# A graph kernel whose four-head attention layers are done in one pass over the gathered rows, with a softmax by chunks

## The diff under test

The four-head layers' lookup, scatter, strips and aggregation give way to one pass (`fused_*`). The table of rows that is gathered gets four more columns, the source's terms (`ROWS` = 260). Per chunk of 20 tiles (CH = 20, 22 chunks, five groups of KF = 4 tiles): TensorE turns the choosing matrices round and multiplies them with a window of 128 destinations' terms, loaded by one small DMA a tile; VectorE adds the term in the row; the scores are turned into 84 rows (4 heads x 21 cells, one of them empty) of 128 edges; scans over flags that are made once give maxima and sums within tiles, a scan on one partition links the tiles, and what earlier chunks added to the node that goes on across the border is scaled by a ratio. The rows of chunk c-1 are weighed, multiplied and added between the steps of chunk c. Products are now added by single tiles, 128 columns wide, in the eight-head layer's aggregation too. The digits of the source numbers, which only the lookup used, are no longer made, and seven kinds of flags are written to DRAM once.

```diff
-ACOLS = N + W2
-SUMS = 4 * (N + P)
+ACOLS = N + P
+ROWS = D + H1
+RING = J * K
+KF = 4
+JF = RING // KF
+CH = RING // 2
+GC = CH // KF
+NC = T // CH
+RF = (CH + 1) * H1
+KINDS = 7
...
-            w = m.acc[:, :, bass.ds(first[2 * b], W2)]
-            dve.tensor_tensor(w, w, m.banks[b][:, :].rearrange("p (f c) -> p f c", f=2), ALU.add
-                              ).then_inc(a.added.sem, 1)
-            dve.wait_ge(a.added.sem, ba + 4 * g + b + 1)
+            for i in range(2):
+                w = m.acc[:, :, bass.ds(first[2 * b + i], P)]
+                bank = m.banks[b][:, i * 2 * P:(i + 1) * 2 * P].rearrange("p (f c) -> p f c", f=2)
+                dve.tensor_tensor(w, w, bank, ALU.add).then_inc(a.added.sem, 1)
+                dve.wait_ge(a.added.sem, ba + 8 * g + 2 * b + i + 1)
...
-                pe.wait_ge(a.added.sem, ba - 4 + 4 * g + b + 1)
-                for f in range(2):
-                    for i in range(2):
-                        k = 2 * b + i
-                        last = pe.matmul(m.banks[b][:, f * W2:(f + 1) * W2], m.rows[:, j * K + k, f * P:(f + 1) * P],
-                                         a.sel[j][:, k, :], start=i == 0, stop=i == 1)
+                pe.wait_ge(a.added.sem, ba - 8 + 8 * g + 2 * b + 2)
+                for i in range(2):
+                    k = 2 * b + i
+                    for f in range(2):
+                        last = pe.matmul(m.banks[b][:, (2 * i + f) * P:(2 * i + f + 1) * P],
+                                         m.rows[:, j * K + k, f * P:(f + 1) * P], a.sel[j][:, k, :],
+                                         start=True, stop=True)
...
+def place_fused(m):
...
+    f.attention = m.banks[3][:, 0:2 * RF].rearrange("p (b h t) -> p b h t", b=2, h=H1)
+    pitch = wide + 1
+    f.tops = m.banks[3][0:1, 2 * RF:2 * RF + 2 * pitch]
+    f.top_sums = m.banks[3][0:1, 2 * RF + 2 * pitch:2 * RF + 4 * pitch]
+    f.pitch, f.wide = pitch, wide
+    f.first, f.second = (m.banks[7][0:RF, i * P:(i + 1) * P] for i in range(2))
+    f.turning = m.banks[4][:, :].rearrange("p (k e) -> p k e", e=P)
+    f.reached = m.banks[5][:, 0:KF * H1].rearrange("p (k h) -> p k h", k=KF)
+    link = m.banks[6]
+    f.x = link[0:RF, 0:P]
+    f.rows = link[0:1, 128:128 + 2 * RF]
+    f.cols, f.sum_cols = link[0:RF, 296:298], link[0:RF, 298:300]
+    f.total_back = link[:, 300:300 + RF]
+    f.grown_back = link[:, 384:384 + RF]
+    f.factor = link[:, 468:470]
...
+def fused_pool(m, pool, layer, tables):
+    f = m.fz
+    m.n.sync.wait(pool, tables)
+    for g in range(T // KF):
+        if g >= JF:
+            pool.wait_ge(f.on_product, PRODUCT0 + T * layer + (g - JF) * KF + KF)
+        for k in range(KF):
+            t = g * KF + k
+            pool.indirect_dma_start(out=m.rows[:, t % RING, :], out_offset=None, in_=m.row_table[:, :],
+                                    in_offset=bass.IndirectOffsetOnAxis(ap=m.src_i[:, t:t + 1], axis=0)
+                                    ).then_inc(f.landed[g % JF], 16)
+def fused_sync(m, sp, layer):
+    f = m.fz
+    label = f"H{layer - 1} tables" if layer else "D tables"
+    m.n.sync.wait(sp, label)
+    f.begun.receive(sp)
     with sp.Fori(0, IT) as it:
-        for j in range(J):
-            sp.wait_ge(s.chosen, it * J + j + G * i + 1)
-            sp.dma_start(s.digits[:, j, :], m.digit_rows[0:1, bass.ds((it * J + j) * K * P, K * P)]
-                         .to_broadcast([P, K * P])).then_inc(s.digits_in[j], 16)
-    st.scattered.receive(sp, 16 * NL)
-    st.fill_in.send(sp.dma_start(st.arrays[H1][3].rearrange("p h c -> p (h c)"),
-                                 m.at_starts.rearrange("(s c) h -> s (c h)", s=NS)), 16)
-
-
-def terms_scalar(m, act, i):
-
-    s = m.lk
-    if not i:
-        act.sem_inc(s.chosen, J)
-    with act.Fori(0, IT) as it:
-        for j in range(J):
-            g = it * J + j + G * i
-            act.wait_ge(s.digits_in[j], 16 * (it + IT * i + 1))
-            act.wait_ge(s.found, g + 1)
-            act.activation(s.one_high[:, j, :], s.digits[0:NP, j, :], ACT.Abs, scale=-1.0, bias=s.place
-                           ).then_inc(s.told, 1)
-            act.wait_ge(s.told, g + 1)
-            act.activation(s.one_high[:, j, :], s.one_high[:, j, :], ACT.Relu, scale=-1.0, bias=1.0
-                           ).then_inc(s.chosen, 1)
-
-
-def terms_tensor(m, pe, i):
-    s = m.lk
-    if not i:
-        pe.sem_inc(s.found, J)
-    terms = m.terms[:, 0].rearrange("p l h -> p (l h)")
-    width = NL * H1
-    with pe.Fori(0, IT) as it:
-        for j in range(J):
-            g = it * J + j + G * i
-            pe.wait_ge(s.chosen, J + g + 1)
-            pe.wait_ge(s.masks, 2 * g + 2)
-            for k in range(K):
-                last = pe.matmul(m.banks[2 * (j % 3) + k // 4][:, k % 4 * width:(k % 4 + 1) * width],
-                                 s.one_high[:, j, k * P:(k + 1) * P], terms, start=True, stop=True)
-            last.then_inc(s.found, 1)
-
-
-def terms_vector(m, dve, step, i):
-
-    s = m.lk
-    if not i:
-        dve.sem_inc(s.masks, 4)
-    m.n.vector.wait(dve, f"H{i - 1} rows" if i else "D terms")
-    step(dve.tensor_scalar(s.sum, m.src_i[:, :], 1.0 / NL, -(0.5 - 0.5 / NL), ALU.mult, ALU.add))
-    step(dve.tensor_scalar(s.sum, s.sum, 12582912.0, None, ALU.add))
-    step(dve.tensor_scalar(s.high, s.sum, -12582912.0, None, ALU.add))
-    step(dve.scalar_tensor_tensor(s.low, s.high, -float(NL), m.src_i[:, :], ALU.mult, ALU.add))
-    half = K // 2
-
-    def choose_low(g, j):
-        return dve.tensor_tensor(s.one_low[:, j], m.iota[:, 0:NL].unsqueeze(1).to_broadcast([P, K, NL]),
-                                 s.low[:, bass.ds(g * K, K)].unsqueeze(2).to_broadcast([P, K, NL]), ALU.is_equal)
-
-    step(choose_low(0, 0))
-    with step.loop(IT, J) as it:
-        for j in range(J):
-            g = it * J + j + G * i
-            dve.wait_ge(s.found, J + g + 1)
-            for b in range(2):
-                dve.tensor_tensor(s.masked[:, j % 3, b * half:(b + 1) * half],
-                                  m.banks[2 * (j % 3) + b][:, 0:half * NL * H1]
-                                  .rearrange("p (k l h) -> p k l h", k=half, l=NL),
-                                  s.one_low[:, j, b * half:(b + 1) * half].unsqueeze(3)
-                                  .to_broadcast([P, half, NL, H1]), ALU.mult).then_inc(s.masks, 1)
-
-            step(choose_low(it * J + j + 1, (j + 1) % J))
-            dve.tensor_reduce(m.edge[:, bass.ds((it * J + j) * K * H1, K * H1)].rearrange("p (k h) -> p k h", h=H1),
-                              s.masked[:, j % 3].rearrange("p k l h -> p k h l"), AX.X, ALU.add).then_inc(s.copied, 1)
-    dve.wait_ge(s.copied, G * (i + 1))
-    dve.sem_inc(m.st.scores_there.sem, 1)
-    m.st.scores_there.sent += 1
+        for b in range(2):
+            c = it * 2 + b
+            sp.wait_ge(f.on_asked, asked(NC * layer + c - 2, TOTALS))
+            for h in range(H1):
+                sp.dma_start(f.flags[h * (CH + 1):h * (CH + 1) + CH, b, :, :].rearrange("p f e -> p (f e)"),
+                             m.run_flags[bass.ds(c * CH, CH), :, :].rearrange("t f e -> t (f e)")
+                             ).then_inc(f.flags_in[b], 16)
+            for kind in range(4):
+                at = kind % 2
+                sp.dma_start(by_head(f.through[:, b, kind])[:, :, at:at + CH],
+                             m.through_flags[kind:kind + 1, bass.ds(c * CH, CH)].unsqueeze(1)
+                             .to_broadcast([1, H1, CH])).then_inc(f.flags_in[b], 16)
+            for i in range(GC):
+                g = c * GC + i
+                sp.wait_ge(f.on_ald, ALD0 + NC * GC * layer - GC + g + 1)
+                first = first_nodes(m, ENGINE.SP, g * KF, KF)
+                for k in range(KF):
+                    sp.dma_start(f.window[:, i, k, :], m.dst_table[bass.ds(first[k], P), :]).then_inc(f.window_in[i], 16)
+def fused_scalar(m, act, step, layer):
+    f, a = m.fz, m.ag
+    groups, tiles = NC * GC * layer, T * layer
+    def choose(c, b, i):
+        g = c * GC + i
+        act.wait_ge(f.on_product, PRODUCT0 + tiles - RING + g * KF + KF)
+        at = (b * GC + i) * KF
+        for k in range(KF):
+            last = act.activation(m.sel[:, at + k, :], a.iota, ACT.Abs, scale=-1.0, bias=a.loc[:, bass.ds(g * KF + k, 1)])
+        step(last)
+        sel = m.sel[:, at:at + KF, :]
+        act.activation(sel, sel, ACT.Relu, scale=-1.0, bias=1.0).then_inc(f.on_chosen, 1)
+    def copy(c, b, i):
+        g = c * GC + i
+        act.wait_ge(f.on_turned_out, groups + g + 1)
+        act.wait_ge(f.on_ald, ALD0 + groups + g - 1)
+        act.activation(f.turned[:, (b * GC + i) % 2], f.turning, ACT.Copy).then_inc(f.on_copied, 1)
+    def chunk(c, b, ahead):
+        choose(c, b, 2)
+        copy(c, b, 1)
+        choose(c, b, 3)
+        copy(c, b, 2)
+        choose(c, b, 4)
+        copy(c, b, 3)
+        copy(c, b, 4)
+        if ahead:
+            choose(c + 1, 1 - b, 0)
```

(302 more changed lines are left out.)

297 lines of the change are left out of this document (134 added, 163 removed).

## What the kernel has to compute

```python
def _gat_layer(x, src, dst, W, a_s, a_d, b, num_nodes):
    H, F = a_s.shape                                   # 4, 64
    h = (x @ W).reshape(num_nodes, H, F)
    al_s = jnp.einsum('nhf,hf->nh', h, a_s)
    al_d = jnp.einsum('nhf,hf->nh', h, a_d)
    e = jax.nn.leaky_relu(al_s[src] + al_d[dst], 0.2)
    emax = jax.ops.segment_max(e, dst, num_segments=num_nodes)
    emax = jnp.where(jnp.isfinite(emax), emax, 0.0)
    ee = jnp.exp(e - emax[dst])
    denom = jax.ops.segment_sum(ee, dst, num_segments=num_nodes)
    alpha = ee / (denom[dst] + 1e-16)
    out = jax.ops.segment_sum(alpha[:, :, None] * h[src], dst, num_segments=num_nodes)
    return out.reshape(num_nodes, H * F) + b
```

## Where the time went without the edit

| what | value |
| --- | --- |
| time, median of 3 executions | 6318.34 us (6316.52 to 6319.18) |
| the profiled execution: its time, its span | 6324.49 us, 6322.7 us |
| mean granted TensorE clock | 0.811 of full speed |
| TensorE products, busy | 4076.9 us (64%) |
| TensorE weight loads, busy | 3435.6 us (54%) |
| VectorE, busy | 3743.2 us (59%) |
| ScalarE, busy | 2641.4 us (42%) |
| GpSimd, busy | 3254.4 us (51%) |
| chain that ended last: GpSimd gathers (L510) | 38% of the span |

### Profiler output for the unedited kernel

How to read it: one execution, slowest core, us unless ns; L and a number is a source line. 1 busy time by engine, 2 the same in 40 slices (tenths; PEclk the granted TensorE clock), 3 DMA queues, 4 the chain that set the end, 5 groups by cost and what they waited for, 6 DMA issues and landing times.

```text
span 6322.7 us, 73814 instructions
## 1 busy us (share of the span) xinstructions
PE 4076.9 (64%) x19252; PEld 3435.6 (54%) x19252; DVE 3743.2 (59%) x5735; ACT 2641.4 (42%) x4634; POOL 3254.4 (51%) x3246
## 2 busy tenths in 40 slices
PE   5888825553377778253877356387764778665877
PEld 3887714443365557143766255376654666554666
DVE  4865526667844442389544467954459644497544
ACT  2111123332444433454654116465545555464553
POOL 0377757778277720040777004077741577433775
PEclk9555567777699889587999679799988899897998
DMA  3233266674133310150333204133332233341333
GB/s 115 70 93 85 64 107 198 197 198 122 29 92 92 93 48 5 31 141 24 105 105 105 54 4 127 27 105 105 105 106 67 77 105 105 89 108 46 105 105 97
DMA packets 412648, 577.70 MB, mean 91 GB/s; under 512 B 210735, under 2 KB 285854, under 8 KB 410883
## 3 DMA queue, kind: packets, MB, share of 16 engines
q0 software_dynamic: 144128, 354.66, 20.0%
q1 hardware_dynamic: 268436, 222.16, 13.1%
HBM read 534.68 MB, written 41.77 MB: 91 GB/s over the span
## 4 chain that ended last, share of the span: by engine, by line
POOL 45%; issue 21%; DVE 17%; PE 10%; DMA 2%; ACT 2%; DVEq 1%; SPq 1%; ACTq 0%; POOLq 0%; PEldq 0%
POOL sb_rows L510 38%; POOL sorted_edges L475 7%; DVE sb_sums L870 4%; DVE sb_sums L1860 4%; PE bank_low L1254 2%; PE bank_low L1040 2%; PE bank_high L1525 1%; DVE sb_sums L927 1%; PE bank_low L1536 1%; DVE sb_sums L1851 1%; PE bank_high L1254 1%; DMA sb_sums<-digit_rows 1%; SPq L1395 1%; PE bank_low L2055 0%; DVE sb_sums L896 0%
## 5 line engine op out<-in xcount | busy, mean ns | idle before, releaser
L510 POOL DMA_INDIRECT sb_rows<-row_table,sb_src_i x2200 | 2175.0, 989 | 1490.5 <-PEq L1044 822.5
L1040 PE MATMUL bank_low<-sb_sums,sb_rows 128*128 128x256 f32 x5280 | 1279.6, 403 | 337.2 <-DVE sb_sums L995 319.8
L1040 PEld LDWEIGHTS bank_low<-sb_sums,sb_rows 128*128 128x128 f32 x5280 | 1052.6, 202 | 564.2 <-DVE sb_sums L995 381.8
L1040 PE MATMUL bank_low<-sb_sel,sb_rows 128*128 128x256 f32 x3520 | 863.6, 408 | 224.5 <-DVE sb_sums L995 201.2
L986 DVE TENSOR_TENSOR sb_rows<-sb_rows,bank_high 128x2048 f32<-128x2048 f32 x220 | 503.3, 2288 | 778.5 <-DMA sb_rows<-row_table,sb_src_i 763.8
L1040 PEld LDWEIGHTS bank_low<-sb_sel,sb_rows 128*128 128x128 f32 x3520 | 713.2, 205 | 374.6 <-DVE sb_sums L995 241.7
L995 DVE TENSOR_TENSOR sb_sums<-sb_sums,bank_low 128x512 f32 x1100 | 755.9, 687 | 265.8 <-DVE sb_sums L995 138.2
L1021 ACT ACTIVATE sb_sums<-sb_w 128x256 f32<-128x256 f32 x1320 | 544.6, 495 | 666.5 <-PEq L1044 666.4
L1755 POOL DMA_INDIRECT at_starts<-sb_w,sb_start_i x100 | 118.7, 1187 | 972.0 <-DMA dst_table<-sb_w 942.8
L1833 PE MATMUL bank_low<-sb_w,sb_sel 125*128 125x100 f32 x2816 | 366.1, 285 | 365.1 <-ACT sb_sel L1817 203.9
L1021 ACT ACTIVATE sb_sel<-sb_w 128x256 f32<-128x256 f32 x880 | 363.0, 495 | 542.1 <-PEq L1044 542.1
(11 more groups left out here) (337 smaller groups left out, 5807.9 us busy)
## 6 DMA issues: line engine op xcount, KB each, us to landing
sb_sums<-q_table SPq DMA_DIRECT2D x440, 128.0 KB
sb_sums<-digit_rows SPq DMA_DIRECT2D x220, 256.0 KB, 3.6
sb_rows<-row_table,sb_src_i POOLq DMA_INDIRECT x2200, 2.8
sb_rows<-in_dst_row SPq DMA_DIRECT2D x55, 512.0 KB, 3.9
sb_rows<-in_efT SPq DMA_DIRECT2D x55, 260.0 KB
row_table<-sb_h SPq DMA_DIRECT2D x4, 2800.0 KB
sb_sums<-sorted_edges SPq DMA_DIRECT2D x55, 144.0 KB, 3.2
sorted_edges<-sb_sums POOLq DMA_INDIRECT x440
```

The costliest lines, as they stand in the source:

```text
L510: pool.indirect_dma_start(out=m.rows[:, j * K + k, 0:width], out_offset=None, in_=table[:, :], in_offset=bass.IndirectOffsetOnAxis(ap=m.sr ...
L1040: last = pe.matmul(m.banks[b][:, f * W2:(f + 1) * W2], m.rows[:, j * K + k, f * P:(f + 1) * P], a.sel[j][:, k, :], start=i == 0, stop=i == 1)
```

## Expected

VectorE was taken to bound the pass: 21 x 39 = 819 us plus 35, 20 and some 23 made 897 a layer against 804, so 93 x 4 = 372 us more. Predicted 6690 us, range 6250 to 7020.

## Timing with the edit

Run time went up by 3.4%.

The changed kernel takes 6529.84 us (median of 4, 6527.54 to 6532.49), the kernel before 6317.43 us in the same comparison: a ratio of 1.0335, with a 95% interval of 1.0322 to 1.0347, 212 us more. The time lies inside the predicted range; the likeliest time was 160 us too high.

A forecast was written before the change was run, and what follows sets the result against it.

The forecast's parts named there:

- That VectorE, not the gathers, would set the chunk: In the one pass: VectorE holds a layer above the gathers' floor of 550 us, 25 us of gathers per chunk.
- The chunk of 39 us: One chunk of 20 tiles in the new pass: VectorE's 29 to 30 us busy plus 7 to 11 us of waits.
- 29 to 30 us of work: VectorE's busy time per chunk: weighings 5.7 us, additions 12, score operations 2.5, softmax operations 9.
- 12 us for 20 additions: VectorE, per chunk: 20 single additions of 256 elements at about 0.42 us, with 0.1 to 0.25 us gaps for waiting.
- The softmax operations: VectorE, per chunk: about 32 short operations at about 0.4 us for 128 elements, 9 us.
- the predicted 93 us more a layer: Each four-head layer: 897 us for the new pass against 804 for the replaced stages; times four, 372 us more.
- The break-even at 34 to 35 us a chunk: In the new pass: at this chunk time the kernel would take as long as before.
- Handovers and register loads as the source of waits: VectorE, per chunk: softmax handovers, score 4 behind products and node-number loads before ten bursts cost 7 to 11 us more.
- a score that stands behind three products: TensorE's stream in each chunk: score 4 waits behind three products, counted within the 7 to 11 us of waits.
- The length of a single addition: VectorE in the new pass: about 0.42 us for 256 elements, scaled from 687 ns for 512.
- The value stage, the eight-head layer's aggregation, stays at the gathers' pace: Outside the fused four-head layers: the value stage keeps the gathers' pace; no separate size given.
- The other side, waits filled, 31 us a chunk and about 6020 us: Rival for the new pass: additions and scores fill every wait, a layer about 729 us; faster was given 0.2.

## Afterwards

### Why the prediction came out right, and where its sum was off

**Main cause.** The one pass is paced by VectorE's single stream of short steps, in turns with TensorE, and not by the gathers. A chunk of 20 tiles takes 36.6 to 37.9 us in the four layers, while its gathers need 25. Against layers of 780 to 783 us before they take 822 to 845: 211 us more in all, of 212 lost. VectorE's work in a layer stayed what it was (512 us before, 537 after), because wide operations gave way to many short ones; and the time that it had waited for gathers came back as waits of its own: of 12 to 13 us idle in a chunk, most are handovers from TensorE, loads of node numbers, additions waiting for each other, and the jump of its loop. The largest single part is the linking of tiles and chunks by the running maximum and sum: a kernel that leaves it out took 6016.5 us, 513 less, of which about 440 are the linking's own and the rest the gap at the jump, which went in three of the four layers with the shorter loop. The second is the control of VectorE's loop: written out straight, with the whole computation in place, the kernel took 6291.3 us, 239 less, and was 0.44% faster than before. Each of the two is larger than the 212 us lost.

**That VectorE, not the gathers, would set the chunk: right.** The prediction set 25 us of gathers a chunk against 39 for VectorE with its waits. GpSimd worked 19 us of a chunk and stood still 255 us of the last layer, waiting for TensorE to free rows. With the additions at fixed positions, so that no node number is loaded on VectorE, the kernel took 6040.7 us and a chunk 30.7 to 32.8, still over the 25 of its gathers.

**The chunk of 39 us, against a measured 37.3 (mean of the four layers): right in kind, partly by luck.** The prediction put 29 to 30 us of work and 7 to 11 of waits. It was 24.5 and 12.8: the work was 5 us too high, the waits some 4 too low against the middle of their span, and the two errors nearly cancelled. The work was over-sized mainly because the gap of a waiting addition was counted in it (12 us for 20 additions; they are busy 8.4). The rest is small: 1.8 us for the scores where 2.5 were put, and 1.1 us by which neighbouring operations overlap (two of 0.39 us on one partition started 0.08 us apart), so that their lengths add up to 25.6 us where VectorE is busy 24.5. The softmax operations are 9.3 us long in sum, where 9 were predicted, and the weighings 6.1 (5.7). In time, 21 chunks x 1.7 us = 36 us a layer are most of the difference between the predicted 93 us more a layer and the measured 53 on the mean.

**The break-even at 34 to 35 us a chunk: confirmed.** With VectorE's loop written out straight a chunk took 34.1 us, and the kernel came out within half a per cent of the kernel before.

**Handovers and register loads as the source of waits: right, but not complete.** The prediction put 7 to 11 us of waits down to four or five handovers in the softmax, to a score that stands behind three products, and to loads of node numbers. Finding the terms of four tiles by one product on TensorE in place of four (which gives three of the four wrong terms) gave 159 us (6371.3 us), about half of what was taken out of its stream, so the two engines do go in turns. One load of node numbers a chunk in place of 11 gave 106 us (6423.6 us), less than the idle time in front of the additions had suggested. What the prediction did not have is the price of the loop: a gap of 3.0 to 4.4 us at each of 36 jumps back, and waits whose values are computed in registers. The length of a single addition it had right, by scaling: about 0.42 us, measured 421 ns. The Trainium skill, "VectorE: DVE Perf Modes", section "The TRN2 errata — SBUF-src ops pay a fixed extra latency per instruction", gives (N + 151) / 0.96 ns for a float32 addition and says that it holds at 512 and 2048 elements; an estimate from it for 256 is 424 ns, and the trace agrees, with 421.

**The value stage, the eight-head layer's aggregation, stays at the gathers' pace: right.** It also went to additions of single tiles, and its last addition ended at 2280.2 us before and 2285.9 after; the tables' part of the next stage began 5.4 us later too.

**The other side, waits filled, 31 us a chunk and about 6020 us:** no kernel with the whole computation came near it. Leaving out the linking got there, with chunks of 30.7 to 32.4 us and 6016.5 us, and so did fixing the positions of the additions, with 6040.7.

What stays open: how the 239 us of the straight loop divide between jumps, waits on register values and register arithmetic. By its idle time about half is the gap after the jump, the rest shorter waits ahead of and between additions. Halving the number of jumps took 39 us off (6491.2 us), 1.9 us a jump, where its gap measures 3.3; VectorE's other waits grew meanwhile. With fixed positions, two layers of the same code, one with the gap and one without, differ by 4.1 us a jump. So a jump is worth between 1.9 and 4 us, by what the other engines do with the time. Open too is what TensorE's lower clock took from the new pass (0.72 to 0.75 over a layer, where the old stages had 0.90). The straight loop made up for the loss at 0.75 in its chunks, so the clock is not what decided it.

### What to carry to other kernels

Before stages are fused to hide one behind another, add up the steps of the engine that all of them use, at the pitch of short dependent operations and with its handovers. If its work per piece comes near the pace of the stream it is meant to hide under, the wait is only given another name. Fixed costs a piece (here some 5.0 us of linking and 1.7 us of jump) call for larger pieces or fewer of them; and look at the first instruction after a loop's jump, in every copy of the loop.
